# Moving the parts of a routing table, the pad writes and a norm within the last batch of an attention and mixture-of-experts kernel

## The edit

In the last batch of attention, two parts of the early table (`early_starts`, `early_table`) move from units 8 and 12 to units 12 and 14 of GpSimd's program. The queue writes the pads before the load of tile 34, not before that of tile 40. In the tiles, the norm of the last batch is given out as four parts at tiles 5 to 8 with its wait at tile 5, not in one piece at tile 6, and most of the routing steps come one tile earlier. In every batch, the two sums of the deviation (`shift = -mean`, `rstd = var + eps`) go from GpSimd to VectorE. ScalarE's read of the table's first entry moves behind the last batch.

```diff
-ADDS_ON_DVE = (0, 1, 2, 3, 5, 15, 16, 24, 25, 26, 27, 28, 29, 30, 31, 32)
-SENDS_AT = 24
+ADDS_ON_DVE = (0, 1, 2, 3, 4, 15, 16, 23, 24, 25, 26, 27, 28, 29, 30, 31)
+SENDS_AT = 23
+PADS_AT = 34
+NORM_AT = 5
...
+            def write_pads():
+
+                sp.wait_ge(s["pads_at"], 1)
+                ends = nc.values_load_multi_w_load_instructions(
+                    ends_u[0:1, :], engines=[mybir.EngineType.SP], min_val=0, max_val=EXP * REGION - P)[1]
+                for end in ends:
+                    sp.dma_start(routed_dram[bass.ds(end, P), :], pad_rows[:, :]).then_inc(s["pads_in"], 16)
...
                 if i == EARLY_TILES // UNROLL:
-                    sp.wait_ge(s["pads_at"], 1)
-                    ends = nc.values_load_multi_w_load_instructions(
-                        ends_u[0:1, :], engines=[mybir.EngineType.SP], min_val=0, max_val=EXP * REGION - P)[1]
-                    for end in ends:
-                        sp.dma_start(routed_dram[bass.ds(end, P), :], pad_rows[:, :]).then_inc(s["pads_in"], 16)
                     sp.wait_ge(s["tab_ok"], 4)
...
                 for r in range(UNROLL):
+                    if UNROLL * i + r == PADS_AT:
+                        write_pads()
                     load_tile(i, r, rows[r])
...
-                if n == 18:
+                if n == 17:
                     ranks(e - 1, "lg_ok", 1, e, 0)
...
-                    if last and u == 14:
-                        act.wait_ge(s["tab_ok"], 2)
-                        of_tile.append(entry(mybir.EngineType.Activation, 0))
...
             act.wait_ge(s["tab_ok"], 2)
+            of_tile.append(entry(mybir.EngineType.Activation, 0))
...
-                if n == 6:
-                    normalize(BATCH - 1)
+                if n == NORM_AT:
+                    act.wait_ge(s["ln_shift"], BATCH)
+                    act.wait_ge(s["scattered"], 16 * TOPK * LT * (BATCH - 1))
+                if NORM_AT <= n < NORM_AT + LT - 1:
+                    norm_rows(n - NORM_AT)
+                if n == NORM_AT + LT - 1:
+                    norm_rows(LT - 1).then_inc(s["xn_ok"], 1)
...
                 ins.then_inc(s["ln_aggr"], 1)
+                hold(dve, "ln_aggr", 1, b, 1)
+                wait(dve, "xn_ok", 1, b, 0)
+                dve.tensor_scalar(shift[:, :], mv[:, :, 0], -1.0, None, ALU.mult)
+                dve.tensor_scalar(rstd[:, :], mv[:, :, 1], EPS, None, ALU.add).then_inc(s["ln_eps"], 1)
...
-                           (19, take_ranks), (20, move_base), (22, slot_numbers))
-            LATE_TABLE = ((21, late_counts), (23, late_gains), (24, late_sums), (25, late_sum_4), (25, late_ends),
+                           (18, take_ranks), (19, move_base), (21, slot_numbers))
+            LATE_TABLE = ((20, late_counts), (23, late_gains), (24, late_sums), (25, late_sum_4), (25, late_ends),
...
-                wait(pool, "ln_aggr", per, n, base + 1)
-                pool.tensor_tensor(rstd[:, :], mv[:, :, 1], eps_t[:, :], ALU.add).then_inc(s["ln_eps"], 1)
                 wait(pool, "ln_eps", per, n, base + 1)
-                pool.tensor_tensor(shift[:, :], zero_t[:, :], mv[:, :, 0], ALU.subtract)
...
-            EARLY_TABLE = ((3, early_counts), (5, early_sums), (7, early_ends), (8, early_starts), (12, early_table))
+            EARLY_TABLE = ((3, early_counts), (5, early_sums), (7, early_ends), (12, early_starts), (14, early_table))
...
-                if n == 5:
+                if n == 4:
                     rsqrt(1, BATCH - 1, 0)
-                if n == 16:
+                if n == 15:
                     chosen(BATCH - 1)
-                if n == 21:
+                if n == 20:
                     slots_of_picks(BATCH - 1)
```

More of the change, by code:

```diff
@@ L903, in bias_evac, with norm_rows @@
                 act.activation(bias_part[h], misc[:, 0, :], ACT.Copy).then_inc(s["bp_ev"], 1)
+            def norm_rows(t):
+                return act.activation(rows_s[:, t, 0:P], y[:, t, :], ACT.Identity,
+                                      bias=shift[:, t:t + 1], scale=rstd[:, t:t + 1])
             def normalize(b):
@@ L908, in normalize @@
                 wait(act, "scattered", 16 * TOPK * LT, b, 0)
[L909 to L912, removed]
+                for t in range(LT - 1):
+                    norm_rows(t)
+                norm_rows(LT - 1).then_inc(s["xn_ok"], 1)
             act.dma_start(ident[:, :], c_ident).then_inc(s["k_in"], 16)
```

## The computation

```python
def attn(x):                       # x: 8 batches x 512 rows x 128, float32, 16 heads of 8
    q, k, v = x @ Wq.T + bq, x @ Wk.T + bk, x @ Wv.T + bv      # split into heads
    f = lambda z: concat([cos(z @ proj / sqrt(8)), sin(z @ proj / sqrt(8))]) / sqrt(128)
    kv = einsum('blhm,blhd->bhmd', f(k), v)
    return einsum('blhm,bhmd->blhd', f(q), kv).reshape(x.shape) @ Wo.T + bo

def ffn(x):                        # 8 experts, hidden 512, the 2 best of each row
    p = softmax(x @ Wr + br); routed = p * top2_mask(p); routed /= routed.sum(-1)
    h = relu(einsum('bsd,edh->ebsh', x, W1) + b1)
    return einsum('bse,ebsd->bsd', routed, einsum('ebsh,ehd->ebsd', h, W2) + b2)

x = layernorm(x + attn(x))
x = layernorm(x + ffn(x))
```

## Where the time went without the edit

| | |
|---|---|
| Median of three runs | 528.61 us (528.0 to 530.58) |
| The profiled execution's own time | 528.95 us |
| Its span | 527.1 us |
| TensorE busy with matmuls | 477.2 us, 91% |
| VectorE busy | 428.2 us, 81% |
| ScalarE busy | 381.8 us, 72% |
| GpSimd busy | 415.1 us, 79% |

### One profiled run, no edit

How to read it: one execution, slowest core, us unless ns; L and a number is a source line. 1 busy time by engine, 2 the same in 40 slices (tenths; PEclk the granted TensorE clock), 3 DMA queues, 4 the chain that set the end, 5 groups by cost and what they waited for, 6 DMA issues and landing times. The chain is left out here.

```text
span 527.1 us, 13206 instructions
## 1 busy us (share of the span) xinstructions
PE 477.2 (91%) x4213; PEld 294.0 (56%) x4213; DVE 428.2 (81%) x906; ACT 381.8 (72%) x533; POOL 415.1 (79%) x477
## 2 busy tenths in 40 slices
PE   6698999999999999999999999888999999999813
PEld 3443444444444444444444454338999988999701
DVE  6769979998998998997997988767778976777554
ACT  3697898899789789789789788675555655555225
POOL 2298179899899899899999989985777787687645
PEclk9799999999999999999999999989999999999957
DMA  2664054164155145245135222032222333222184
GB/s 82 173 190 136 3 150 150 32 161 141 38 144 158 57 132 145 62 113 169 60 84 148 81 61 74 0 79 57 68 62 73 95 98 92 68 73 62 36 306 177
DMA packets 43375, 53.93 MB, mean 102 GB/s; under 512 B 8731, under 2 KB 31493, under 8 KB 43309
## 3 DMA queue, kind: packets, MB, share of 16 engines
q1 hardware_dynamic: 38421, 43.76, 29.3%
q0 software_dynamic: 4320, 8.95, 5.3%
q10 hardware_dynamic: 568, 0.38, 0.3%
HBM read 35.13 MB, written 17.94 MB: 101 GB/s over the span
## 5 line engine op out<-in xcount | busy, mean ns | idle before, releaser
L1084 DVE TENSOR_SCALAR turns<-ang 128x1024 f16<-128x1024 f32 x128 | 155.4, 1216 | 32.4 <-PE ang L587 22.0
L890 ACT ACTIVATE feats<-ang 128x1024 f32<-128x1024 f32 x128 | 131.8, 1029 | 52.4 <-PE ang L596 50.1
L1461 POOL TENSOR_TENSOR feats<-feats 128x1024 f32<-128x1024 f32 x56 | 113.1, 2024 | 35.4 <-ACT feats L891 34.5
L891 ACT ACTIVATE feats<-ang 128x1024 f32<-128x1024 f32 x128 | 131.4, 1027 | 0.0
L1092 DVE TENSOR_TENSOR feats<-feats 128x1024 f32<-128x1024 f32 x72 | 108.3, 1505 | 2.0 <-ACT feats L891 2.0
L1613 POOL DMA_INDIRECT routed_dram<-rows_s,slots x64 | 80.8, 1262 | 19.0 <-issue 18.3
L1643 POOL DMA_INDIRECT expert_dram<-feats x71 | 69.9, 984 | 26.7 <-DVE feats L1385 18.1
L596 PE MATMUL ang<-turns,negi 128*128 128x512 f16 x256 | 78.3, 387 | 8.6 <-DVE turns L1084 7.9
L803 PE MATMUL ang<-feats 128*128 128x128 f32 x568 | 76.2, 277 | 3.3 <-ACT feats L961 1.3
L961 ACT ACTIVATE feats<-experts 128x644 f32 x71 | 52.5, 739 | 35.0 <-DVE feats L1385 27.3
L812 PE MATMUL ang<-experts,feats 128*128 x568 | 75.5, 276 | 1.3 <-DVE feats L1345 1.3
(11 more groups left out here) (203 smaller groups left out, 590.6 us busy)
## 6 DMA issues: line engine op xcount, KB each, us to landing
stk<-parts_dram SPq DMA_DIRECT2D x189, 96.0 KB
parts_dram<-parts SPq DMA_DIRECT2D x16, 384.0 KB, 2.8
feats<-routed_dram SPq DMA_DIRECT2D x72, 65.5 KB
experts<-ffn_W SPq DMA_DIRECT2D x16, 256.0 KB, 4.2
feats<-expert_dram SPq DMA_DIRECT2D x16, 256.0 KB, 5.2
out<-feats SPq DMA_DIRECT2D x8, 256.0 KB, 2.2
x_all<-attn_x SPq DMA_DIRECT2D x7, 256.0 KB, 5.2
expert_dram<-feats POOLq DMA_INDIRECT x71
```

The source lines that it names most:

```text
L890: act.activation(f[:, 0, :], a, ACT.Sin, scale=TWO_PI)
L891: act.activation(f[:, 1, :], a, ACT.Sin, scale=TWO_PI / 2).then_inc(s["sines"], 1)
L1084: dve.tensor_scalar(turns[:, u % 2, :], ang[:, slot(ph, u), :], MAGIC, -MAGIC, ALU.add, ALU.add)\
L1461: pool.tensor_tensor(f, f, f, ALU.mult).then_inc(s["sq_p"], 1)
```

## On the chip

New time over old: 1.0142, so slower.

The kernel got slower: 536.90 us median (534.77 to 537.80, nine runs) against 528.94 us (528.0 to 530.58, ten runs), 8.0 us more between the medians. The ratio of the runs is 1.0142 with a 95% interval of 1.0125 to 1.016. The prediction had said 530.0 us, with 532.8 as its upper end.

What follows compares the result with a forecast made beforehand. Three things were taken to bind: late GpSimd in the last attention batch, the norm's shift, and the queue's pads at tile 40. Terms +2.0 +0.9 +0.4 -2.0 = +1.3 us on 528.6 gave about 530.0 us, range 526.0 to 532.8.

Steps and rivals of the forecast that it cites:

- the two sums on VectorE: In every batch, the deviation's two sums move from GpSimd to VectorE; counted as nothing.
- the table's new place: End of the last attention batch: table ends near 346.6 instead of 342.8 us, so the tile loop starts 2.0 us later.
- what attention gains is lost in front of the loads: Between attention and tile loop: the gain of about 2.0 us doesn't carry through, since the first tile load goes out later.
- the last sines: End of the last attention batch: expected about 2.0 us earlier, along with the slots and last roundings.
- The slots: GpSimd's slot multiplication in the last attention batch, put before the table's last 3.4 us: about 2.0 us earlier.
- The norm loses 0.9 us by waiting a tile earlier: Norm in the tiles: the wait moves before tile 5 while the shift hardly comes earlier; about 0.9 us lost.
- The pads give back 2.0 us and cost 0.4: Pads written at tile 34: 2.0 us back at tile 40, about 0.4 us lost by holding up loads of tiles 34 and 35.
- The rival of the forecast: Table read in time, so attention's 2.0 us carries through beside tile 40's 2.0 us: near 525 us; chance of faster 0.22.

## Review

### Why the prediction was wrong

The forecast was 530.0 us and the kernel took 536.9, 8.0 us more than before. Two terms of the sum failed: the two sums on VectorE, put at nothing, and the table's new place, put at 2.0 us. These two parts make 6.4 of the 8.0 us: with the two sums back on GpSimd and the table's two parts back in their old units, everything else as changed, the kernel took 530.51 us. Put back alone, the table's parts gave back 5.0 us (531.93) and the sums 2.4 (534.50, of four runs only; between the means it is 2.1).

- **"The two sums on VectorE count as nothing": this step failed, the term had no reason given.** Their work is nearly nothing, 0.16 us each. But the first sum came out of the moments while GpSimd squared 128x1024 elements (1.90 us), stood still until that square ended, and took 1.19 us; behind it in VectorE's program stood the rounding of unit 6, for which TensorE waits. Each of batches 1 to 6 took 0.6 us longer (41.65 us and not 41.04 in the first five): 3.6 us. With the sums behind that rounding, they took 0.16 us each in batches 2 to 6 and unit 6 came on time, which shows the place to be the cause; yet from batch 2 on another 0.5 us was lost around unit 11, and the kernel stayed at 536.4 us. In the last batch the sums on VectorE helped (the tiles began 0.6 us sooner with the table in its new place, 1.8 us sooner with it in its old one), which is one reason why taking them back gained 2.4 us and not 3.6. The profile before already had the sign: the squares of VectorE took 1505 ns in the mean, where one alone took 1.21 us, and one that began just behind a square of GpSimd took 2.94 us. Its page, then its timeline:

```profile
L1092 DVE TENSOR_TENSOR feats<-feats 128x1024 f32<-128x1024 f32 x72 | 108.3, 1505 | 2.0 <-ACT feats L891 2.0
```

```profile
327.46 1.90 POOL L1461 TENSOR_TENSOR feats<-feats 128x1024 f32<-128x1024 f32 x1
327.50 2.94 DVE L1092 TENSOR_TENSOR feats<-feats 128x1024 f32<-128x1024 f32 x1
```

- **The table in its new place delays the tiles: the mechanism was right, but this term was mis-sized, 2.0 us for 3.2 to 4.4.** Forecast was a start 2.0 us later, since the table ends later, the queue reads it after that, and what attention gains is lost in front of the loads. The start came 3.1 us later, and 4.4 later than with the table's parts alone put back (47.1 us from the last batch's first sine to the first max, 51.4 with them moved). The 1.1 us between 3.1 and the forecast 2.0 are three pieces. GpSimd's durations were taken from a place where fewer of its instructions met a square of VectorE; in the new place two of the table's last took 1.38 and 1.32 us and not 0.39 and 0.27, and the table was written 4.4 us later and not 3.8. The queue needed 3.1 us from the table to the first load and not 2.8. And the loads took 0.2 us longer to land. The rest of the change hid more of it: with the table alone put back this stretch was 1.3 us shorter than before the change. With the sums on GpSimd the table's place costs 3.2 us there (52.0 and 48.8). Before the change the queue's last wait ahead of its first load, 1.6 us, was for a product of TensorE, so the table had that much to spare; after it the table was last. That the loads and nothing else set the start was right: with TensorE's last product put ahead of its own wait for the table, the last sines came 4.9 us earlier in their batch, VectorE waited 9.32 us for the loads and not 2.47, and the tiles began 2.1 us later. The slots came 2.5 us earlier, near the forecast 2.0, but the last sines came 0.9 us later and not 2.0 earlier: the prediction had not seen that TensorE's wait for the table stood in front of the last unit's product (4.37 us after the change). By this run that wait cost nothing.

- **The norm loses 0.9 us by waiting a tile earlier: the wait came as forecast, its price differs from trace to trace with the clock.** TensorE waited 2.29 us at tile 5 after the change, and tiles 0 to 10 took 0.2 us more than before. In four of the seven traces with the new norm, those tiles took 24.7 to 24.8 us and not 23.1. In these four the granted clock fell right behind that wait (over tiles 0 to 5 it was 0.91 to 0.95 of full speed, in the other three 1.00), and the next eight matmuls took 1.70 to 2.05 us and not 1.13. One of these had the pads alone moved back, which can't reach those tiles: here a term of the sum is 0.2 us in one execution and 1.9 in another. No run put the norm alone back, so its share of the 1.7 us that stay with the sums and the table put back isn't shown.

- **The pads give back 2.0 us and cost 0.4: this term was too good by 1.0 us.** The queue, freed of the pads, still waited 4.2 us for the last scatter in front of tile 40. From tile 36 to 41 the kernel gained 1.6 us, but tiles 10 to 36 lost 1.1, and not by the pads as forecast: with the pads alone written in front of tile 40 again that delay stayed (tiles 30 to 35 took 12.98 us, 12.31 with the pads at tile 34 and 10.94 before the change). There, in the changed kernel, ScalarE waited 4.36 us for GpSimd's first addition after its scatters. GpSimd's routing steps were moved a tile earlier, about 2.0 us, yet its last scatter went out only 0.4 us earlier behind the first max (66.6 us, before 67.1), while its first addition was due a tile sooner. No run put the steps alone back, so that they cause this delay is argued and not shown. The sum here was -0.6 us and not -1.6.

The rival of the forecast, that the table is read in time and both gains carry through (525 us), was farther off: the first load went out 2.8 us later in its batch. Of the 8.6 us between the two traces 1.3 lie in batch 0, which the change doesn't touch; the granted clock was lower there (0.67 of full speed between 20 and 30 us, 0.79 before).

### What to carry to other kernels

When an instruction moves between VectorE and GpSimd, cost it by what the other engine runs at that moment and by what stands behind it in its new program, not by its own time: four elements took 1.19 us and held up a product of TensorE. A piece that another queue reads before it can start (a table) is priced from its end to the first load; putting it behind work that was late moves the wait to where nothing hides it (here the table had 1.6 us to spare and came 4.4 us later). And a gate of several conditions gives back only the distance to the next one.

### What the runs showed of the hardware that was not expected

- Small instructions of VectorE and GpSimd waited for the other's large square in both directions, to its end: VectorE's sum 1.19 us for 0.16, GpSimd's shift 1.25 us for 0.20. The Trainium skill's "SBUF — State Buffer", section "Who interferes with whom", puts it so: "Issue order, not op shape, decides who blocks". The traces agree: VectorE's sum, begun 0.7 us behind a square of GpSimd, waited for it, and GpSimd's shift, begun 0.03 us behind a square of VectorE, waited while that square took 1.22 us, the time of one alone.
- The granted clock didn't answer to equal idle times equally. TensorE waited 1.81 us for a rounding at the end of attention in the kernel before and 1.82 us in the one with the table's parts back; in the first the clock was then 0.52 of full speed over 2.5 us, in the second 1.00. At tile 5 it stayed at 1.00 after 2.29 us, fell to 0.58 after 2.45 us in another kernel, and fell after 2.28 and 2.29 us in two more.
- A better local order can make a worse steady one: with the sums behind the rounding, batch 1 took 41.02 us and batches 2 to 5 took 41.57 each.
